# Expert weights and routing in pieces inside attention steps, and late routing between expert units

## The chip, the core and the metric

One core of one Trainium2 chip runs the kernel. The metric is the device time of one execution in microseconds; the times shown are medians of several runs. The engines are TensorE (matmuls and transposes into PSUM; PE in the profile, its weight loads PEld), VectorE (DVE), ScalarE (ACT), GpSimd (POOL) and the queue that issues transfers (SP). They run their own instruction streams and wait for one another on semaphores that the kernel sets by hand.

## What is computed

One decoder layer on 32 sequences of 64 tokens, width 128, in float32. Its three parts each end in a residual sum and a layer norm: a convolution over the sequence through Fourier transforms, a causal cross attention with 16 heads of 64, and a mixture of 32 experts with two shared ones. The last part, cut:

```python
scores = sigmoid(x @ gate_w.T)                    # [T, 32]
sc = scores + e_bias                              # used for choosing only
group_scores = top_k(sc.reshape(T, 8, 4), 2)[0].sum(-1)
masked = where(expert is in one of the 4 best groups, sc, 0)
topk_idx = top_k(masked, 6)[1]
topk_w = scores at topk_idx;  topk_w = 2.5 * topk_w / (topk_w.sum(-1) + 1e-20)
combine = zeros([T, 32]) with topk_w at topk_idx
h = square(relu(einsum('th,eih->tei', x, up_w))) * combine[:, :, None]
moe = einsum('tei,ehi->th', h, down_w)
shared = square(relu(x @ shared_up_w.T)) @ shared_down_w.T
out = layernorm(x + moe + shared)
```

## The kernel before

The 2048 tokens are 16 tiles (NT) of 128. Matmuls that need float32 accuracy are three matmuls on rounded parts: each operand is a high part and a low part (`hi`, `lo`; `lo` = value minus `hi`), and `split` (L1001 to L1003) issues hi*hi, lo*hi, hi*lo. ScalarE makes the high parts by a copy, GpSimd the low ones by a subtraction.

**Attention.** `att_steps` runs 16 steps and three more that drain the pipeline (LAGS = 3). Step n works on four tiles at once: on tile n the transposed context, the query products (in even steps, for two tiles), the scores and the mask; on n-1 the exponential, the sums and the value products; on n-2 the transposed softmax and the outputs of the heads; on n-3 the output product (L1152), the residual, the norm (`x2`) and its transpose. Steps 0 to 3 and the drain are straight code, steps 4 to 15 a loop with a body of four. On each engine the order within a step is the order in which `step` lists the work. In a step GpSimd does the lower part of the context (L395), two tiny norm operations (L400, L402), the softmax's normalization of n-1 (L407), its subtraction of the maximum for n (L431) and the lower part of x2 (L435). VectorE evicts query products with a bias (L851), values (L859), sums (L865), residual and statistics (L882 to L886), x2 (L875), mask (L909) and maximum (L911).

**Drain.** In the three drain steps TensorE transposes the 36 weight tiles (18 up, 18 down) from `up_nat` and `down_nat`, four to a PSUM bank (L1189); ScalarE evicts each bank twice (a plain copy, L562, and the rounded high part, L566), GpSimd subtracts (L425). Twelve tiles (EARLY_TILES) are routed there: TensorE's logits (L1100), ScalarE's sigmoid, GpSimd's bias, then 36 linked VectorE operations (`router_sums` to `router_parts`, L784 to L843), in which an operation mostly waits for the one before. The shares become three bfloat16 parts (`c3`), are transposed (L1216) and evicted to `comb_t`.

**Experts.** `ffn_steps` runs four groups (NG) of 512 tokens; a group is 18 units (NC): 16 of two experts each, two of the shared experts. Group 0 is straight code, groups 1 to 3 a loop. In unit c TensorE issues the up product (three matmuls), for c < 16 the spread of the token shares over the expert's rows (L1266), and with a lag of five units the down product (three matmuls, L1244 to L1246). ScalarE writes the relu (L599). VectorE multiplies it by the shares (`weighted`, L948), then by the relu again from PSUM (`inner`, L961). ScalarE rounds the result (L620), GpSimd makes its lower part (L458). PSUM: three banks for up products, three for shares, one for the down sum, one for turning back to tokens. VectorE adds x2 to the down sum at the fifth unit of the next group (L932), and four units on begin the statistics of the last norm. Between units 2 and 12 of group 0 VectorE routes the last four tiles (LATE_TILES), six bundles of about six operations.

Of the kernel before, what the change touches and what calls it, by code (L numbers as in the profile page):

```python
# [6 lines left out]
P = 128  # L7
# [36 lines left out]
EARLY_TILES = range(NT - TPG)  # L44
LATE_TILES = range(NT - TPG, NT)
# [40 lines left out]
def decoder(nc, const_cols, consts, x, ctx, mask, lam_re, lam_im, c_re, c_im, skip_d, ln_g, ln_b,  # L86
            wq, bq, wkv, bkv, wo, bo, gate_w, e_bias, up_w, down_w, sh_up, sh_down, out):
    with ExitStack() as stack:
# [39 lines left out]
        w_full = [att_a[:, i * 4 * P:(i + 1) * 4 * P] for i in range(4)]  # L128
        relu_sl = [att_a[:, i * TG:(i + 1) * TG] for i in range(3)]
        prod_sl = [att_a[:, (3 + i) * TG:(4 + i) * TG] for i in range(3)]  # L130

        att_b = sb("att_b", [P, IN_SLOTS * TG])
        inner_sl = [att_b[:, i * TG:(i + 1) * TG] for i in range(IN_SLOTS)]
# [6 lines left out]
        comb_t = att_d[0:3 * E, 0:NT * P // 2].bitcast(BF16)  # L140
        y_sb = att_d[:, NT * P // 2:NT * P // 2 + TG]
        fin = att_d[:, NT * P // 2 + TG:NT * P // 2 + 2 * TG].rearrange("p (j d) -> p j d", j=TPG)
# [11 lines left out]
        n_up = NC * P  # L154
        parts = sb("parts", [P, 4 * n_up + (IN_SLOTS + 3) * TG], F32R)
        T = NT * P
        x1t_hi, x1t_lo = parts[:, 0:T], parts[:, T:2 * T]
# [6 lines left out]
        up_hi, up_lo, dn_hi, dn_lo = (parts[:, i * n_up:(i + 1) * n_up].rearrange("p (c m) -> p c m", c=NC) for i in range(4))  # L164
        in_hi = [parts[:, 4 * n_up + i * TG:4 * n_up + (i + 1) * TG] for i in range(IN_SLOTS)]
        in_lo = [parts[:, 4 * n_up + (IN_SLOTS + i) * TG:4 * n_up + (IN_SLOTS + i + 1) * TG] for i in range(3)]
# [15 lines left out]
        up_nat, down_nat = sb("up_nat", [P, NC, D]), sb("down_nat", [P, NC * P])  # L182
        gate_nat, gate_t, eb_b = sb("gate_nat", [E, D]), sb("gate_t", [P, E]), sb("eb_b", [P, E])
        spread = u_sb[0:3 * E, 0:NT // 2, :].rearrange("p j d -> p (j d)").bitcast(BF16).rearrange("p (c a i) -> p c a i", c=NRC, a=2)
        r_1_sb = sb("r_1", [P, 4, len(EARLY_TILES)])
# [3 lines left out]
        n_e, n_g = len(EARLY_TILES) * E, len(EARLY_TILES) * G  # L189
        r_room = maskb[:, :, :].rearrange("p b k -> p (b k)")  # L190
        r_a = [r_room[:, 0:NT * E]] + [r_room[:, NT * E + i * n_e:NT * E + (i + 1) * n_e] for i in range(4)]
        r_room = att_d[:, 2 * T // 2:]
# [1115 lines left out]
```

## Time and profile before

| | us |
|---|---|
| three runs: median (lowest to highest) | 413.99 (412.45 to 415.39) |
| the profiled execution, its own time | 415.41 |
| its span, first to last instruction | 413.6 |
| PE busy | 355.7 (86%) |
| DVE busy | 302.2 (73%) |
| POOL busy | 239.7 (58%) |
| ACT busy | 216.3 (52%) |

All durations come from that one profiled execution, on a clock that starts with its first instruction. A row of a timeline gives start, duration, engine, line, operation, output and inputs, a count where several are merged, and in brackets how long the engine idled before it and what ended that. Consecutive matmuls overlap in the records, so the distance between starts is what one costs. A tile named `att_d` or `maskb` in a row of the routing is only the memory that it reuses.

### The profile page before, as it was taken

How to read it: one execution, taken by the hardware profiler on the slowest of the kernel's cores; microseconds unless marked ns; L12 is line 12 of the kernel's file. 1: busy time of each engine (PE TensorE's matmuls, PEld its weight loads, DVE VectorE, ACT ScalarE, POOL GpSimd, SP SyncE). 2: the span in 40 equal slices, each digit the busy share in tenths (PEclk: the TensorE clock that was granted, in tenths of full speed). 3: DMA queues.
4: the chain of work that ended last, by engine and by line, in shares of the span. 5: the costliest groups of instructions: out<-in, count | busy, mean ns of one | idle time of the engine just before them, and what ended most of it. 6: DMA issues, size and time to landing. Idle time of an engine off the chain costs nothing.

```text
span 413.6 us, 9988 instructions
## 1 busy us (share of the span) xinstructions
PE 355.7 (86%) x3665; PEld 289.6 (70%) x3665; DVE 302.2 (73%) x621; ACT 216.3 (52%) x448; POOL 239.7 (58%) x265
## 2 busy tenths in 40 slices
PE   0499687999999999999999967577779999999991
PEld 0345576899989999998999957445456776776760
DVE  3869767567666767666766568789998898888861
ACT  3444556453543546353544375363537687686771
POOL 0499826363535355462535476634448797897891
PEclk9999898999999999999999968868989999999997
DMA  3991000000000000000000000000000000000000
GB/s 91 362 266 28 7 8 8 8 8 4 11 5 10 6 6 6 6 0 0 0 0 0 2 0 2 0 2 0 0 1 1 2 1 25 0 16 9 0 25 25
DMA packets 11835, 9.86 MB, mean 24 GB/s; under 512 B 1401, under 2 KB 10402, under 8 KB 11810
## 3 DMA queue, kind: packets, MB, share of 16 engines
q1 hardware_dynamic: 11810, 9.53, 8.1%
q8 instruction: 15, 0.25, 0.2%
q14 instruction: 10, 0.08, 0.1%
HBM read 8.48 MB, written 1.05 MB: 23 GB/s over the span
## 4 chain that ended last, share of the span: by engine, by line
PE 44%; DVE 24%; POOL 14%; issue 8%; ACT 6%; DMA 1%; SPq 1%; DVEq 0%; POOLq 0%; ACTq 0%
PE psum L1001 6%; PE psum L1002 5%; PE psum L1003 5%; POOL att_a L431 5%; POOL att_a L407 4%; PE psum L1152 4%; PE psum L1174 4%; PE psum L1244 3%; DVE att_a L948 3%; PE psum L1245 3%; PE psum L1246 3%; PE psum L1266 2%; ACT att_a L546 2%; DVE cst L865 2%; PE psum L1032 2%
## 5 line engine op out<-in xcount | busy, mean ns | idle before, releaser
L458 POOL TENSOR_TENSOR parts<-att_b,parts 128x512 fp32r<-128x512 f32 x72 | 92.0, 1291 | 38.1 <-ACT parts L620 30.1
L599 ACT ACTIVATE att_a<-psum 128x512 f32<-128x512 f32 x72 | 42.9, 599 | 35.1 <-PE psum L1003 34.3
L1001 PE MATMUL psum<-parts 128*128 (+2 forms) x160 | 52.4, 328 | 4.2 <-ACT att_d L527 3.1
L961 DVE SCALAR_TENSOR_TENSOR att_b<-psum,att_a 128x512 f32<-128x512 f32 x72 | 49.4, 691 | 4.0 <-ACT att_a L599 0.9
L948 DVE TENSOR_TENSOR att_a<-psum,att_a 128x512 f32<-128x512 f32 x64 | 44.0, 688 | 11.0 <-ACT att_a L599 7.1
L620 ACT ACTIVATE parts<-att_b 128x512 fp32r<-128x512 f32 x72 | 44.9, 625 | 11.1 <-DVE att_b L961 11.1
L1002 PE MATMUL psum<-parts 128*128 (+2 forms) x160 | 49.8, 311 | 0.0
L1003 PE MATMUL psum<-parts 128*128 (+2 forms) x160 | 49.7, 310 | 0.0
L431 POOL TENSOR_TENSOR att_a<-att_a,cst 128x1024 f32<-128x1024 f32 x16 | 30.5, 1904 | 32.0 <-DVE cst L911 32.0
L400 POOL TENSOR_TENSOR lnst<-lnst,eps 128x1 f32<-128x1 f32 x16 | 3.0, 189 | 72.2 <-DVE lnst L886 72.2
L1244 PE MATMUL psum<-parts 128*128 128x512 f32 x72 | 40.1, 556 | 1.5 <-POOL parts L458 0.8
L1001 PE MATMUL psum<-x2t_hi,parts 128*128 (+1 forms) x72 | 31.8, 442 | 10.2 <-DVE att_b L961 10.2
L1152 PE MATMUL psum<-wo_sb,att_c 128*128 128x128 f32 x256 | 34.6, 293 | 6.1 <-ACT x2t_hi L576 6.1
L1152 PEld LDWEIGHTS psum<-wo_sb,att_c 128*128 128x128 f32 x256 | 33.7, 207 | 7.8 <-ACT att_c L571 6.4
L1174 PE MATMUL psum<-ctxt,att_d 128*64 128x64 f32 x1024 | 36.4, 225 | 2.7 <-ACT parts L537 1.1
L553 ACT ACTIVATE att_b<-psum 128x1024 f32<-128x1024 f32 x16 | 16.4, 1024 | 41.2 <-PE psum L1160 41.2
L1174 PEld LDWEIGHTS psum<-ctxt,att_d 128*64 128x64 f32 x1024 | 32.5, 138 | 7.3 <-issue 5.1
L571 ACT ACTIVATE att_c<-psum 128x512 f32<-128x512 f32 x32 | 19.1, 613 | 35.2 <-PE psum L1199 35.2
L1001 PEld LDWEIGHTS psum<-parts 128*128 128x128 f32 x160 | 31.8, 199 | 6.6 <-ACT att_d L527 4.4
L1003 PEld LDWEIGHTS psum<-parts 128*128 128x128 f32 x160 | 31.5, 197 | 1.4
L851 DVE TENSOR_TENSOR att_d<-psum,g_b 128x512 f32<-128x512 f32 x32 | 21.6, 677 | 14.9 <-PE psum L1003 14.9
L1002 PEld LDWEIGHTS psum<-parts 128*128 128x128 f32 x160 | 31.8, 199 | 0.7
(203 smaller groups left out, 843.3 us busy)
## 6 DMA issues: line engine op xcount, KB each, us to landing
x_sb<-x SPq DMA_DIRECT2D x4, 256.0 KB, 6.3
ctx<-ctx SPq DMA_DIRECT2D x16, 64.0 KB, 1.8
out<-att_d SPq DMA_DIRECT2D x4, 256.0 KB, 2.3
cst<-consts SPq DMA_DIRECT2D x1, 560.0 KB, 6.6
att_a<-L_xattn_Wq SPq DMA_DIRECT2D x1, 512.0 KB
att_a<-L_xattn_Wkv SPq DMA_DIRECT2D x1, 512.0 KB
att_c<-L_xattn_Wkv SPq DMA_DIRECT2D x1, 512.0 KB, 6.6
bv_b<-L_xattn_bkv SPq DMA_DIRECT2D x1, 512.0 KB, 8.0
```

Of the source, the lines that this page charges most:

```text
L431: tt(m, m, over(st[:, 0, :], [P, H, S], 2), ALU.subtract).then_inc(pool_sub, 1)
L458: tt(in_lo[c % 3], inner_sl[c % IN_SLOTS], f32(in_hi[c % IN_SLOTS]), ALU.subtract).then_inc(pool_inlo, 1)
L599: activation(relu_sl[c % 3], bank(H_BANKS[c % 3]), ACT.Relu).then_inc(act_relu, 1)
L620: activation(in_hi[c % IN_SLOTS], inner_sl[c % IN_SLOTS], ACT.Copy).then_inc(act_inhi, 1)
L948: tt(prod_sl[c % 3], bank(SHARE_BANKS[c % 3]), relu_sl[c % 3], ALU.mult).then_inc(dve_prod, 1)
L961: stt(inner_sl[c % IN_SLOTS], bank(H_BANKS[c % 3]), 0.0, once, ALU.max, ALU.mult).then_inc(dve_inner, 1)
L1001: mm(out, w[0], v[0], start=True, stop=False)
L1002: mm(out, w[1], v[0], start=False, stop=False)
L1003: return mm(out, w[0], v[1], start=False, stop=True)
L1152: last = mm(res, ot[t3.two][:, c, :], wo_sb[:, c, :], start=c == 0, stop=c == HP - 1)
L1174: last = mm(bank(2 + b)[(h % 2) * S:(h % 2 + 1) * S, (h // 2) * S:(h // 2 + 1) * S], zq[:, 2 * (s % 2) + b, h, :], ctxt[t.slot][:, b * S:( ...
L1244: mm(bank(DOWN), dn_hi[:, c, :], in_hi[c % IN_SLOTS], start=c == 0, stop=False)
```

## The change

All loops over steps and groups become straight code. `weights` and routing are cut up and placed:

- Weight tiles form ten groups (WEIGHT_GROUPS, up to four tiles each); groups 0 to 4 are turned in steps 5 to 9, 5 and 6 in steps 14 and 15, 7 to 9 in drain steps 16 and 17 (WEIGHTS_AT). They use bank 6, which the context's transpose uses at the start of each step. ScalarE's plain copy goes back over the natural weights (`nat`).
- The tiles are routed in three turns (`routings`): tiles 0 to 3 in steps 8 to 11, 4 to 7 in steps 12 to 15, and the last eight together between units 14 of group 0 and 16 of group 1. `router(k)` is a generator with 19 pieces of mostly two or three operations. The sigmoid becomes an exponential on ScalarE, plus one on GpSimd and a reciprocal on VectorE.
- The drain steps hold units 0 to 8 of group 0 (DRAIN_UNITS). Until unit 12 only two banks each serve up products and shares; later three.
- For odd units of the 16 routed ones in ROUTING_LATE (units 14 to 34, counted through) ScalarE squares its relu and VectorE makes one product instead of two.

```diff
-EARLY_TILES = range(NT - TPG)
-LATE_TILES = range(NT - TPG, NT)
-        def att_steps(eng, step):
-            for s in range(ATT_SLOTS):
-                step(0, s)
-            with eng.Fori(1, NT // ATT_SLOTS) as q:
...
+        def att_steps(step):
+            for n in range(NT + LAGS):
+                step(n // ATT_SLOTS, n % ATT_SLOTS)
+        WEIGHT_GROUPS = ((0, 4), (4, 4), (8, 2), (10, 4), (14, 4), (18, 4), (22, 4), (26, 4), (30, 4), (34, 2))
+        WEIGHTS_AT = {5: (0,), 6: (1,), 7: (2,), 8: (3,), 9: (4,), 14: (5,), 15: (6,), 16: (7, 8), 17: (9,)}
+        def units_of(unit, n, half):
+            for c in range(DRAIN_UNITS[2 * (n - NT) + half], DRAIN_UNITS[2 * (n - NT) + half + 1]):
+                unit(0, c)
+        MARKS_LATE, LOGITS_LATE, ROUTE_LATE = (0, 9), (0, 12), (0, 13)
+        ROUTING_LATE = range(14, NC + 17)
+        DRAIN_UNITS = (0, 1, 2, 3, 5, 7, 9)
+        SHARE_UNITS = {2: (1, 16), 3: (1, 17)}
+        def squared(g, c):
+            return g * NC + c in ROUTING_LATE and c % 2 == 1 and c < NRC
+        def h_bank(g, c):
+            return (0, 1)[c % 2] if g == 0 and c < 12 else (0, 1, 4)[c % 3]
...
         @block.gpsimd
+            def scores(k):
+                w = routings[k]
+                pool.wait_ge(act_sig, k + 1)
+                tt(w.val(2), w.val(2), one_col[:, 0:1].unsqueeze(2).broadcast_to([P, w.nt, E]), ALU.add).then_inc(pool_plus1, 1)
+                pool.wait_ge(dve_score, k + 1)
+                tt(w.val(1), w.val(0), over(eb_b[:, :], [P, w.nt, E], 1), ALU.add).then_inc(pool_biased, 1)
+            def weights_rest(k):
+                n, count = WEIGHT_GROUPS[k]
+                pool.wait_ge(act_whi, 2 * k + 2)
+                tt(weight(n, count, 1), nat[:, n:n + count, :].rearrange("p c m -> p (c m)"), f32(weight(n, count, 0)), ALU.subtract).then_inc(pool_wlo, 1)
             def unit(g, c):
...
                 tt(in_lo[c % 3], inner_sl[c % IN_SLOTS], f32(in_hi[c % IN_SLOTS]), ALU.subtract).then_inc(pool_inlo, 1)
+                if (g, c) == ROUTE_LATE:
+                    scores(2)
+            def step(q, s):
+                if q * ATT_SLOTS + s in (8, 12):
+                    scores(q - 2)
...
+                weights_of(n, 0, weights_rest)
+                weights_of(n, 1, weights_rest)
                 if t.live:
                     m, st = sm[t.slot].rearrange("p h b k -> p (h b) k"), stat[t.slot]
                     pool.wait_ge(dve_max, t.n(1, 1))
...
         @block.scalar
+            def route(k):
+                w = routings[k]
+                act.wait_ge(pe_lg, k + 1)
+                if k:
+                    act.wait_ge(dve_r, k * N_ROUTER)
+                activation(w.val_ap[2], bank(7)[:, 4 * P - w.nt * E:4 * P], ACT.Exp, scale=-1.0).then_inc(act_sig, 1)
+            def unit(g, c):
+                act.wait_ge(pe_h, g * NC + (c + 1))
+                if squared(g, c):
+                    activation(relu_sl[c % 3], bank(h_bank(g, c)), ACT.Relu).then_inc(act_once, 1)
+                    act.wait_ge(act_once, once.next())
+                    activation(relu_sl[c % 3], relu_sl[c % 3], ACT.Square).then_inc(act_relu, 1)
...
         @block.vector
+            def router(k):
+                w = routings[k]
+                val, grp, one = w.val, w.grp, w.one
+                dve.wait_ge(pool_plus1, k + 1)
+                nc.vector.reciprocal(w.val_ap[0], w.val_ap[2]).then_inc(dve_score, 1)
+                yield
+                dve.wait_ge(pool_biased, k + 1)
...
+                yield from best(w, TOPK, E, val(3), val(4), val(5), val(6), val(7))
+                then(tt(val(4), val(0), val(3), ALU.mult))
+                then(red(one(2), val(4), AX.X, ALU.add))
+                yield
...
+            def some_routing(n, count):
+                if 8 <= n < NT:
+                    for _ in range(count):
+                        next(routers[n // TPG - 2], None)
+            def squares_weighted(g, c):
...
+                tt(inner_sl[c % IN_SLOTS], bank(share_bank(g, c)), relu_sl[c % 3], ALU.mult).then_inc(dve_inner, 1)
             def unit(g, c):
+                if squared(g, c):
+                    squares_weighted(g, c)
...
+                if g * NC + c in ROUTING_LATE:
+                    next(routers[2], None)
             def step(q, s):
                 if t.live and s % 2 == 0:
+                    some_routing(n, 1 + s // 2)
                     queries(1)
+                    some_routing(n, 1)
                     queries(3)
+                    some_routing(n, 1)
...
                 if t1.live:
                     values()
+                some_routing(n, 2 - s % 2)
...
+                some_routing(n, 1)
                 if t3.live:
                     x2()
+                if n >= NT:
+                    units_of(unit, n, 0)
...
+                if n in (11, 15):
+                    some_routing(n, 30)
+                if n >= NT:
+                    units_of(unit, n, 1)
         @block.tensor
+                if n == NT:
+                    pe.wait_ge(act_whi, 14)
+                    shares(1)
...
+                    if n - 1 in WEIGHTS_AT:
+                        pe.wait_ge(act_whi, 2 * WEIGHTS_AT[n - 1][-1] + 2)
                     tr(bank(6)[:, 0:P], ctx_sl[t.slot][:, :], ident).then_inc(pe_ctxt, 1)
...
+                weights_of(n, 0, weights_turned)
+                if n >= NT:
+                    units_of(unit, n, 0)
...
                     pe.wait_ge(dve_x2, t3.n(1, 1))
+                    if routed_at(n) is not None:
+                        logits(routed_at(n))
                     tr(bank(7)[:, 2 * P:3 * P], x2_sl[t3.two][:, :], ident).then_inc(pe_x2t, 1)
+                weights_of(n, 1, weights_turned)
+                if n >= NT:
+                    units_of(unit, n, 1)
```

`weights_of(n, part, do)` calls `do` for the weight groups of step n; `routed_at` gives turn 0 in step 7 and turn 1 in step 11; `some_routing` calls the next pieces of the turn of step n. In `unit` on TensorE the late logits are issued in unit 12 of group 0, the shares of groups 2 and 3 in units 16 and 17 of group 1, behind a wait for the last routing operation.

## Rows read from the trace of the kernel before

**Rows 1.** Busy time by stage: stretch, length, busy time of each engine, clock, DMA

```profile
95.40:229.00 133.60, 131.43 (x2159) 122.21 (x2157) 90.78 (x162) 60.28 (x131) 61.41 (x69) 1.00 0.02 4
229.00:261.80 32.80, 24.09 (x263) 22.56 (x264) 22.37 (x67) 19.86 (x46) 19.60 (x30) 0.84 0.01 1
261.80:320.10 58.30, 45.71 (x175) 30.56 (x176) 52.50 (x96) 28.11 (x52) 32.00 (x29) 0.86 0.00 1
320.10:349.60 29.50, 29.30 (x130) 21.04 (x128) 25.20 (x45) 21.33 (x42) 24.56 (x23) 1.00 0.03 10
```

**Rows 2.** Chain that ended last: start, length, work; sums of groups 0 and 1

```profile
320.14 0.69 DVE att_d L932
...
349.56 0.69 DVE att_d L932
```

**Rows 3.** Timeline of TensorE: step 14, then logits and weights of the drain

```profile
213.50 1.95 PE L1152 MATMUL psum<-wo_sb,att_c 128*128 128x128 f32 x16
...
216.25 2.33 PE L1174 MATMUL psum<-ctxt,att_d 128*64 128x64 f32 x64
218.51 1.91 PE L1199 MATMUL psum<-att_b,v 64*64 64x64 f32 x64
...
230.84 2.76 PE L1100 MATMUL psum<-gate_t,x2t 128*128 128x32 f32 x24
...
236.18 1.47 PE L1189 MATMUL psum<-cst,up_nat 128*128 128x128 f32 x12
```

**Rows 4.** The page's costliest groups: busy time, mean ns, idle before

```profile
L458 POOL TENSOR_TENSOR parts<-att_b,parts 128x512 fp32r<-128x512 f32 x72 | 92.0, 1291 | 38.1 <-ACT parts L620 30.1
L599 ACT ACTIVATE att_a<-psum 128x512 f32<-128x512 f32 x72 | 42.9, 599 | 35.1 <-PE psum L1003 34.3
...
L961 DVE SCALAR_TENSOR_TENSOR att_b<-psum,att_a 128x512 f32<-128x512 f32 x72 | 49.4, 691 | 4.0 <-ACT att_a L599 0.9
L948 DVE TENSOR_TENSOR att_a<-psum,att_a 128x512 f32<-128x512 f32 x64 | 44.0, 688 | 11.0 <-ACT att_a L599 7.1
```

**Rows 5.** Timeline of GpSimd at the start of step 14

```profile
206.81 1.90 POOL L431 TENSOR_TENSOR att_a<-att_a,cst 128x1024 f32<-128x1024 f32 x1 [1.11 <-DVE cst L911]
...
209.09 0.47 POOL L395 TENSOR_TENSOR parts<-ctxt,parts 128x128 fp32r<-128x128 f32 x1
```

**Rows 6.** Timeline of VectorE at the start of step 14

```profile
205.50 1.22 DVE L911 TENSOR_REDUCE cst<-att_a 128x16 f32<-128x1024 f32 x1
207.41 0.69 DVE L851 TENSOR_TENSOR att_d<-psum,g_b 128x512 f32<-128x512 f32 x1 [0.68 <-PE psum L1003]
208.85 0.69 DVE L851 TENSOR_TENSOR att_d<-psum,g_b 128x512 f32<-128x512 f32 x1 [0.75 <-PE psum L1003]
```

**Rows 7.** Timeline of VectorE: sizes of reciprocals and of a routing operation

```profile
211.30 0.25 DVE L869 RECIPROCAL cst<-cst 128x16 f32<-128x16 f32 x1
...
287.12 0.29 DVE L784 TENSOR_TENSOR att_d<-maskb,bv_b 128x128 f32<-128x128 f32 x1
...
299.69 0.18 DVE L833 RECIPROCAL r<-r 128x4 f32<-128x4 f32 x1
```

**Rows 8.** Timeline of VectorE: routing of four tiles in group 0

```profile
274.53 1.27 DVE L808 TENSOR_TENSOR att_d<-maskb 128x32 f32<-128x32 f32 x1
...
280.13 1.11 DVE L793 TENSOR_SCALAR r<-r 128x4 f32<-128x4 f32 x1
281.27 1.23 DVE L794 TENSOR_TENSOR att_d<-att_d,r 128x32 f32<-128x32 f32 x1
282.53 0.19 DVE L795 TENSOR_TENSOR att_d<-att_d 128x32 f32<-128x32 f32 x1
...
304.69 1.31 DVE L843 CAST bv_b<-att_d 128x128 bf16<-128x128 f32 x1
```

**Rows 9.** Timeline of GpSimd beside the routing of group 0

```profile
279.91 2.54 POOL L458 TENSOR_TENSOR parts<-att_b,parts 128x512 fp32r<-128x512 f32 x2 [1.55 <-PE psum L1246]
```

**Rows 10.** Timeline of TensorE: scores of step 2, in straight code

```profile
75.88 2.34 PE L1174 MATMUL psum<-ctxt,att_d 128*64 128x64 f32 x64
```

More of the change, by code:

```diff
@@ L202, in sems @@
+        routings, first_tile = (four, four, eight), (0, TPG, 2 * TPG)
+        one_col = sb("one_col", [P, 1])
         def sems(names):
@@ L622, in tail @@
+            att_steps(step)
             def tail():
@@ L778, in best_cut @@
[L778 to L781 removed]
+            def best_cut(w, n_best, src, n, gt, tie):
+                for j in range(w.nt):
+                    last = nc.vector.max(w.eight[:, j, :], src[:, j, :])
                 then(last)
[L783 removed]
+                yield
+                cut = w.eight[:, :, n_best - 1].unsqueeze(2).broadcast_to([P, w.nt, n])
@@ L828, in router_shares @@
[L828 to L843 removed]
+                yield
@@ new lines, in plus_x2, with final_stats @@
+            def plus_x2(g):
+                dve.wait_ge(pe_down, g * NC + NC)
+                tt(y_sb, bank(DOWN), x2t[:, bass.ds(g * TG, TG)], ALU.add).then_inc(dve_y, 1)
+            def final_stats(g, tiles):
+                dve.wait_ge(pe_fin, g + 1)
+                for j in tiles:
+                    nc.vector.bn_stats(fst[:, j, :], bank(FIN)[:, j * P:(j + 1) * P])
+                dve.drain()
+                for j in tiles:
+                    nc.vector.bn_aggr(fmv[:, j, :], fst[:, j, :]).then_inc(dve_fmv, 1)
@@ new lines, in inner @@
+            def inner(g, c):
+                if c < NRC:
+                    dve.wait_ge(dve_prod, products.n)
+                    once = prod_sl[c % 3]
+                else:
+                    dve.wait_ge(act_relu, g * NC + (c + 1))
+                    once = relu_sl[c % 3]
+                if some(g * NC + (c + 1 - IN_SLOTS)):
+                    dve.wait_ge(pool_inlo, g * NC + (c + 1 - IN_SLOTS))
+                stt(inner_sl[c % IN_SLOTS], bank(h_bank(g, c)), 0.0, once, ALU.max, ALU.mult).then_inc(dve_inner, 1)
@@ L1161, in step, with weights_turned @@
                     last.then_inc(pe_at, 1)
+                def weights_turned(k):
+                    if t.live:
+                        pe.wait_ge(act_ctxt, t.n(2, 2))
+                    elif k:
+                        pe.wait_ge(act_whi, 2 * k)
+                        pe.wait_ge(act_ct, 2)
+                    if k == 0:
+                        pe.wait_ge(act_gate, 1)
+                    first, count = WEIGHT_GROUPS[k]
+                    for i in range(count):
+                        last = tr(bank(6)[:, i * P:(i + 1) * P], nat[:, first + i, :], ident)
+                    last.then_inc(pe_wffn, 1)
+                weights_of(n, 0, weights_turned)
+                if n >= NT:
+                    units_of(unit, n, 0)
                 if t.live:
```

688 lines of the change are left out of this document (327 added, 361 removed).

## The prediction

> **What bounds the kernel now.** I read the busy times by stage first, then the chain of work that ended last, then the timelines of one attention step and of the first expert group, engine by engine.
>
> The stage view [rows 1] shows three regimes. In the attention loop TensorE is busy 131.4 of 133.6 us at full clock: there the kernel is as long as what TensorE issues. In the drain behind it (229.0 to 261.8) TensorE is busy 24.1 of 32.8 us and the granted clock falls to 0.84: the last tiles' softmax and norm chains, 36 weight transposes with their rounding and the routing of twelve tiles follow one another. In the first expert group (261.8 to 320.1) VectorE is busy 52.5 of 58.3 us: it routes the last four tiles between the units. A later group takes 29.42 us from its sum to the next one's [rows 2], with TensorE busy nearly throughout: 1.63 us a unit, and 0.233 for each of its 124 matmuls of 512 columns (0.5 us goes to four transposes). At that rate drain and first group hold well over 30 us that TensorE doesn't need, and the change goes for these.
>
> **Pieces in the attention steps.** 26 of the 36 weight tiles are transposed in steps 5 to 9, 14 and 15; twelve took 1.47 us [rows 3], so 0.12 each and 3.1 us. Logits of eight tiles: 2.76 us for twelve tiles [rows 3], 1.8 us. Four share transposes 0.5, the gate's 0.2. TensorE is the bound in this stretch, so all 5.6 us count. ScalarE's two roundings of a weight group (two passes of 0.6 [rows 4]) fall into its wait between the transposed softmax and the outputs of the heads; TensorE needs their bank only at the next step's first transpose, behind 2.26 us of scores and 1.91 of outputs [rows 3]. GpSimd's subtraction of 1.29 [rows 4] goes between its two softmax passes, where it waits for VectorE's maximum. Both I cost at nothing; without that cover a weight group would cost up to 1.3, over the seven groups 9 us.
>
> Routing of tiles 0 to 7 is cut into 19 pieces a turn, one or two at a time where VectorE waits. Two places are not covered. At steps 8 and 12 the first piece, a reciprocal, waits for GpSimd's plus-one, and that stands behind GpSimd's subtraction of the step before: 206.81 + 1.90, the lower part of x2 and then 0.46 for itself, 209.6 [rows 5]. VectorE would be free at 206.7; behind the waiting piece stand its query eviction (207.41 now) and, for it, TensorE's sixth query product. 128 columns of reciprocal: 0.18 at 4 and 0.25 at 16 columns [rows 7] give 6 ns a column, 0.9 us. So the eviction ends at 211.2; TensorE wants it at about 209.3, as three products of 0.72 [rows 6] lie between. With the evictions behind it I take 2.2 us, twice, and just under half a microsecond at steps 10 and 14 for pieces that wait for the subtraction's end: 5.3 us; bounds 0 (slack takes it) and 9 (each VectorE delay in full). Step 16, which TensorE enters at 229.0 now [rows 1], starts at 229.0 + 5.6 + 5.3 = 239.9.
>
> **The drain with nine units in it.** TensorE's work: value products 6 x 0.233 = 1.4; output product and softmax transposes of steps 16 and 17, 2 x 2.75, one more output product 1.95; outputs of the heads 2 x 1.91 [all rows 3]; ten weight tiles 1.2; shares 0.5; x2 transposes 0.4; the first four matmuls of nine units 8.4; four down products 2.8. That is 26.0. Ahead of it TensorE waits for the shares of tiles 4 to 7, whose last two pieces VectorE flushes behind step 15's maximum, beside GpSimd's subtraction: some 3.2 us. For waits between the chains, with only two banks for the units, I add 1.5. So 30.7 us; bounds 26.0 (all waits hidden) and 36.0 (the drain's 32.8 of now plus the 3.2). Unit 9 starts at 270.6. Units 9 to 13 are 5 x 1.63 and the late logits 1.8, so unit 14 starts at 280.6. Its up product 0.84, relu 0.60, product and inner 0.69 each [rows 4] and handovers: VectorE is done with it at 283.6.
>
> **The eight late tiles.** This is the part that decides. VectorE now pays 1.38 a unit against TensorE's 1.63. On odd units ScalarE squares its relu and VectorE makes one product, 0.69. ScalarE has room: two relus, a square and two roundings are 3.0 of the 3.26 us of two units.
>
> The first piece waits for GpSimd's plus-one, which stands behind the lower half of unit 13, which waits for ScalarE's rounding of unit 13, which is queued behind relu and square of unit 15: 0.6 + 0.6 + 1.29 + 0.7 and handovers, 3.3 us after inner 14. Behind it on VectorE stand the next products, and TensorE waits for their banks three units on. A reciprocal of 256 columns by the same slope: 1.7 (bounds 0.42, a plain pass, and 1.7). Together 5.0 us: 288.6.
>
> Units 15 to 32 hold the other 18 pieces. A 128-column operation takes 0.29 [rows 7] and one of 512 columns 0.69 [rows 4], so 256 take 0.42 (64 of them 0.22), and the pieces sum to 12.6 us with their links. Eight plain units 8 x 1.38 and ten short ones (squared, or shared experts) 10 x 0.69: 17.9. Sum and statistics of group 0: 25.2 - 16 x 1.38 - 2 x 0.69 = 1.7 [rows 1, 4]. On top come stalls. Beside GpSimd's pass a 4-column scalar operation took 1.11 us and a 32-column product 1.23, the next one 0.19 [rows 8], and the two long ones end where GpSimd's two passes end [rows 9]: a routing operation that begins inside a pass waits for its end, up to 1.29. The Trainium skill, page Advanced Engine Details and Errata, section VectorE Performance Modes, states such a rule: the second Vector port is shared with GpSimd, and the two block each other. By it the trace agrees, with 1.11 against 0.19; taken at its widest it gives the time of rival (d), by the rows it is the sum below.
>
> How often? Where VectorE is the bound, GpSimd's pass of a unit begins some 0.7 us after that unit's inner and lasts to 2.0. A plain unit's piece is mostly through before; a squared unit's comes 1.34 after the inner before it and waits the remaining 0.66. Nine times 0.66 and 3 us for the long pieces: 9 us. Bounds 0 and 18 x 1.29 = 23.
>
> Sum: 288.6 + 12.6 + 17.9 + 1.7 + 9 = 329.8. TensorE stands at the shares of group 2, which want the last piece; then two shares 1.1 and units 35 to 40, 9.6 us: the sum of group 1 at 340.5, where it is 349.56 now [rows 2]. What follows is the same work, so the span loses 9.1 us and is 404.5. The profiled execution took 415.41, 1.8 over its span of 413.6, so 406.3 in its terms; against the runs' median, 413.99, it is 404.9. I forecast 405.
>
> **Rivals.** (a) The forecast, VectorE the bound in units 14 to 32: 397 to 409.5. Chance 0.50.
> (b) The pieces slip past GpSimd's passes: stalls 2 instead of 9, start waits half (2.6 and 1.6 less), so 394; with every term at its lower bound it would go on to some 380. For it: GpSimd gets its input later when VectorE is late. Against: in group 0 nearly every pass beside routing cost VectorE something (c). Chance 0.19, 385 to 397.
> (c) The stalls stay as in group 0 now, where eleven operations from 274.53 to 304.69 [rows 8] took 9.6 us more than their short twins, beside two passes for each of six bundles: 0.8 to 0.9 a pass, 18 x 0.9 = 16, 7 more than I take: 412, no change that can be told. Chance 0.18, 409.5 to 418.
> (d) Slower, by the port: both operations of a piece wait, 0.92 and 1.04 more as in the two long rows at 280 [rows 8], 35 us instead of 9: 431. It ends slower where stalls pass 22 us. Against: two in a row need GpSimd's passes back to back, which come only where its queue has fallen behind. Chance 0.08.
> (e) The straight-line code must be fetched for every step where a loop ran. TensorE's 4316 records of twelve steps [rows 1] come from a third of the code now, so 2,900 are new, 3,400 with the groups, 27 times a block of scores (128 records). Were each lengthened by half, 1.2 us, it makes 32 us: 437; it ends slower from 0.85 us each. Against it: steps 0 to 3 are straight already, and a block of scores took 2.34 us there and 2.33 in the loop [rows 10, 3]. Chance 0.05. The Trainium skill, same page, section ISA Cache, gives TensorE an instruction cache of 128 KB in lines of 256 instructions; that a missing line costs time here, the two rows just named don't bear out.
>
> **Numbers.** About 1% is what a measurement of this kernel can tell from no change, so faster is below 409.9 and slower above 418.1. Faster: (b) and nearly all of (a), 0.68. Within 1%: (c) and the rest of (a), 0.20. Slower: (d) and (e), 0.12 or so. The range from 390 to 415 leaves out those two and the ends of (b) and (c).
>
> **What would show it.** Right: step 16's value products start near 240; TensorE's new stalls at steps 8 and 12 stand on VectorE's query eviction; nine units run before the last x2 transposition; units 14 to 32 take some 46 us, short routing operations being stretched to GpSimd's ends; from the sum of group 1 on the sums lie 29.4 apart. Wrong: that stretch at 1.63 a unit (then b), or score blocks longer than 2.4 us in the steps that were a loop (then e). The prediction fails most easily in the 9 us of stalls and in the drain's 30.7.

## The result, and the profile after

The changed kernel took 410.07 us (median of four runs) beside 414.69 for the kernel before on the same chip: a ratio of 0.9896, 95% interval 0.9862 to 0.9931. So it is faster, by about 1%, where 2.2% was forecast; the prediction's own line for "faster" was 409.9. Timed again beside the first experiments it took 410.79 beside 414.11, a ratio of 0.9915 (0.9888 to 0.9942). The gain is 3.3 to 4.6 us; 9.1 were forecast. One of the first four executions took 454.01 us at a mean granted clock of 0.748, and the ratio is of the other three, at 409.53 to 410.43.

Busy time by stage of the kernel after, with the columns of [rows 1]: step 16 up to unit 9, units 9 to 13, units 14 to 32, the tail up to the sum of group 1, and one later group:

```profile
237.90:270.80 32.90, 28.12 (x264) 22.79 (x265) 20.40 (x39) 20.11 (x41) 18.06 (x22) 0.90 0.00 1
270.80:283.60 12.80, 12.80 (x65) 9.61 (x64) 9.57 (x14) 7.79 (x15) 10.16 (x12) 1.00 0.01 3
283.60:331.00 47.40, 36.56 (x136) 24.23 (x135) 40.81 (x86) 28.31 (x52) 28.02 (x26) 0.89 0.00 1
331.00:344.00 13.00, 12.87 (x55) 9.44 (x56) 8.84 (x14) 8.74 (x17) 8.50 (x7) 0.87 0.07 21
344.00:373.30 29.30, 29.25 (x130) 21.04 (x129) 25.01 (x45) 21.19 (x41) 24.52 (x23) 1.00 0.03 10
```

The drain and the first group are no longer two stages of 32.8 and 58.3 us [rows 1]; the sum of group 1 comes at 343.98 (last row of VectorE's timeline below) instead of 349.56 [rows 2]. Units 9 to 13 and the later group run at full clock with TensorE busy throughout. The other three stretches show a granted clock of 0.87 to 0.90. TensorE's timeline after shows where, at the start of step 16 and behind unit 33:

```profile
237.51 0.33 PE L1386 MATMUL psum<-cst 128*128 128x128 f32 x1
241.57 0.63 PE L1193 MATMUL psum<-ident,cst 128*96 128x128 bf16 x4 [3.73 <-DVE cst L916]
241.96 0.78 PE L1084 MATMUL psum<-parts 128*128 128x512 f32 x1
242.53 0.63 PE L1085 MATMUL psum<-parts 128*128 128x512 f32 x1
242.96 0.63 PE L1086 MATMUL psum<-parts 128*128 128x512 f32 x1
...
244.66 2.70 PE L1328 MATMUL psum<-wo_sb,att_c 128*128 128x128 f32 x16
...
331.13 0.40 PE L1193 MATMUL psum<-ident,v 128*96 128x128 bf16 x4 [2.34 <-DVE v L916]
331.33 0.56 PE L1084 MATMUL psum<-x2t_hi,parts 128*128 128x512 f32 x1
331.69 0.63 PE L1085 MATMUL psum<-x2t_hi,parts 128*128 128x512 f32 x1
332.12 0.63 PE L1086 MATMUL psum<-x2t_lo,parts 128*128 128x512 f32 x1
...
335.40 0.58 PE L1221 MATMUL psum<-parts 128*128 128x512 f32 x1
335.82 0.40 PE L1222 MATMUL psum<-parts 128*128 128x512 f32 x1
336.05 0.39 PE L1223 MATMUL psum<-parts 128*128 128x512 f32 x1
```

Read the distances of starts. Behind each wait a matmul of 512 columns costs 0.43 us (242.53 to 242.96, 331.69 to 332.12) where it costs 0.23 at the end of the list (335.82 to 336.05), and the output product takes 2.70 where [rows 3] has 1.95. The granted clock is 0.50 from 242.5 to 245.5 and from 332 to 335: the lower of its two levels, 1.2 GHz instead of 2.4, for about four microseconds each time.

VectorE's timeline after, from unit 14 on, with the first routing piece and the longest operations of two others:

```profile
282.90 0.69 DVE L970 SCALAR_TENSOR_TENSOR nat<-psum,att_d 128x512 f32<-128x512 f32 x1
286.91 1.75 DVE L877 RECIPROCAL u_sb<-u_sb 128x256 f32<-128x256 f32 x1 [3.32 <-POOL u_sb L461]
...
289.50 1.36 DVE L884 TENSOR_TENSOR u_sb<-u_sb 128x128 f32<-128x128 f32 x1 [0.29 <-POOL u_sb L463]
290.79 1.35 DVE L885 TENSOR_TENSOR u_sb<-u_sb 128x128 f32<-128x128 f32 x1
...
301.19 1.23 DVE L865 TENSOR_SCALAR v<-v 128x8 f32<-128x8 f32 x1
302.45 1.27 DVE L866 TENSOR_TENSOR v<-v 128x64 f32<-128x64 f32 x1
...
311.77 0.69 DVE L948 TENSOR_TENSOR nat<-psum,att_d 128x512 f32<-128x512 f32 x1 [1.12 <-ACT att_d L615]
...
330.69 0.29 DVE L916 CAST v<-wo_sb 128x256 bf16<-128x256 f32 x1
...
343.98 0.68 DVE L932 TENSOR_TENSOR att_d<-psum,x2t 128x512 f32<-128x512 f32 x1
```

GpSimd's timeline beside it:

```profile
286.26 0.61 POOL L461 TENSOR_TENSOR u_sb<-u_sb,one_col 128x256 f32<-128x256 f32 x1
288.74 0.73 POOL L463 TENSOR_TENSOR u_sb<-u_sb,eb_b 128x256 f32<-128x256 f32 x1 [1.87 <-DVE u_sb L877]
289.42 2.57 POOL L486 TENSOR_TENSOR parts<-nat,parts 128x512 fp32r<-128x512 f32 x2
```

L884 and L885, 0.29 us of work each, begin inside the two passes that GpSimd runs from 289.42 to 291.99 and end with them, within 0.2 us. A scalar operation on 8 columns takes 1.23. From the first reciprocal to the last piece there are eleven such operations, together 9.0 us over the shortest time of the same operation in any run: the picture of [rows 8, 9], forecast at 9. The start wait (3.3 forecast, 3.32) and the long reciprocal (1.7, 1.75) are as forecast too.

### The profile page after: what moved, and what is told of

It reads as the page before. It is cut to its first block, busy times and chain, and to the rows that moved or that the text cites. A ratio compares the mean times of both kernels' runs of the same rounds, so it can differ in the third digit from the quotient of the medians.

```text
span 407.9 us, 9343 instructions
## 1 busy us (share of the span) xinstructions
PE 351.7 (86%) x3665; PEld 285.1 (70%) x3665; DVE 302.1 (74%) x649; ACT 219.8 (54%) x450; POOL 238.1 (58%) x266
## 4 chain that ended last, share of the span: by engine, by line
PE 48%; DVE 28%; POOL 9%; ACT 7%; issue 5%; DMA 1%; SPq 1%; DVEq 0%; ACTq 0%; POOLq 0%
PE psum L1084 6%; PE psum L1085 6%; PE psum L1086 6%; PE psum L1368 5%; PE psum L1328 5%; POOL att_a L523 3%; PE psum L1221 3%; DVE cst L1012 3%; DVE cst L1066 3%; PE psum L1223 3%; PE psum L1222 3%; PE psum L1245 2%; PE psum L1336 2%; DVE att_a L1064 2%; PE psum L1379 2%
## 5 line engine op out<-in xcount | busy, mean ns | idle before, releaser
L486 POOL TENSOR_TENSOR parts<-nat,parts 128x512 fp32r<-128x512 f32 x48 | 61.9, 1302 | 19.1 <-ACT parts L639 13.7
L1084 PE MATMUL psum<-parts 128*128 128x256 f32 (+1 forms) x160 | 52.7, 329 | 9.6 <-DVE att_d L998 6.2
L617 ACT ACTIVATE att_d<-psum 128x512 f32<-128x512 f32 x63 | 37.7, 598 | 29.0 <-PE psum L1086 28.2
L1086 PE MATMUL psum<-parts 128*128 128x256 f32 (+1 forms) x160 | 49.9, 312 | 0.0
L1085 PE MATMUL psum<-parts 128*128 128x256 f32 (+1 forms) x160 | 49.9, 312 | 0.0
L956 DVE TENSOR_TENSOR att_d<-psum,att_d 128x512 f32<-128x512 f32 x55 | 37.9, 690 | 15.6 <-ACT att_d L617 15.4
L523 POOL TENSOR_TENSOR att_a<-att_a,cst 128x1024 f32<-128x1024 f32 x16 | 30.5, 1909 | 22.3 <-DVE cst L1066 22.3
L486 POOL TENSOR_TENSOR parts<-att_b,parts 128x512 fp32r<-128x512 f32 x24 | 30.9, 1294 | 12.4 <-ACT parts L639 12.4
L1084 PE MATMUL psum<-x2t_hi,parts 128*128 128x512 f32 x72 | 31.8, 442 | 6.4 <-DVE att_b L970 3.3
L1328 PEld LDWEIGHTS psum<-wo_sb,att_c 128*128 128x128 f32 x256 | 31.9, 196 | 1.7 <-issue 0.4
L639 ACT ACTIVATE parts<-nat 128x512 fp32r<-128x512 f32 x48 | 29.9, 622 | 4.4 <-DVE nat L948 2.5
L513 POOL TENSOR_TENSOR att_a<-att_a,cst 128x1024 f32<-128x1024 f32 x16 | 30.5, 1904 | 2.9 <-DVE cst L1016 2.9
L1328 PE MATMUL psum<-wo_sb,att_c 128*128 128x128 f32 x256 | 32.0, 279 | 0.0
```

Of the source, the lines that this page charges most:

```text
L486: tt(in_lo[c % 3], inner_sl[c % IN_SLOTS], f32(in_hi[c % IN_SLOTS]), ALU.subtract).then_inc(pool_inlo, 1)
L513: tt(m, m, over(st[:, 3, :], [P, H, S], 2), ALU.mult).then_inc(pool_norm, 1)
L523: tt(m, m, over(st[:, 0, :], [P, H, S], 2), ALU.subtract).then_inc(pool_sub, 1)
L617: activation(relu_sl[c % 3], bank(h_bank(g, c)), ACT.Relu).then_inc(act_relu, 1)
L639: activation(in_hi[c % IN_SLOTS], inner_sl[c % IN_SLOTS], ACT.Copy).then_inc(act_inhi, 1)
L956: tt(prod_sl[c % 3], bank(share_bank(g, c)), relu_sl[c % 3], ALU.mult).then_inc(dve_prod, 1)
```

## The experiments

Of each experiment's profile two distances are given where they decide: from the first late reciprocal to the end of the last late piece (the stretch), and from there to the sum of group 1 (the tail). The comparison for all of them is the re-timed kernel, with 43.9 us and 13.0 us. Times that are "less" or "more" are by the medians, against its 410.79. The runs stood on four chips, and each ratio is to the kernel before on the same chip; where the ratios say something else than the medians, both are given.

**The changed kernel again.**

> The changed kernel once more, unaltered, on the chip that runs the next three, so that they are read against it and not against another day's. Every theory: ratio to the kernel before 0.985 to 0.994, a span of about 408 us, TensorE waiting 3.7 us for the shares of tiles 4 to 7 at the start of step 16 and then working at half clock for some 4 us.

410.79 us; span of the profiled execution 409.7. All as expected; the span is 1.8 longer than in the first profile, and it is the early steps that differ: step 2's values are evicted at 75.00 here and at 73.18 in the first profile, although nothing differs between the two programs. In the fifteen profiles of changed kernels the distance between the evictions of steps 1 and 2 is 13.4 us nine times and 14.8 six times; in the profile of before it is 14.7. So 1.4 us of the 5.7 between the first two profiles are not the change's.

**GpSimd's pass nearly gone.**

```diff
-  tt(in_lo[c % 3], inner_sl[c % IN_SLOTS], f32(in_hi[c % IN_SLOTS]), ALU.subtract)
+  w = 8 if g * NC + c in ROUTING_LATE else TG
+  tt(in_lo[c % 3][:, 0:w], inner_sl[c % IN_SLOTS][:, 0:w], f32(in_hi[c % IN_SLOTS][:, 0:w]), ALU.subtract)
```

> GpSimd's lower part of the units 14 to 34 of the first two groups is taken over 8 of 512 columns, so its pass there shrinks from 1.29 us to next to nothing; the rest of the lower part keeps old values, and that part of the result is left out. Every other instruction stays. Theory 1 (VectorE's short routing operations are held to the end of GpSimd's pass): the operations that took 0.79 to 1.54 us go back to 0.06 to 0.29, units 15 to 32 lose some 9 us of VectorE's time, and the time falls by 7 to 10 us. Rival (the long times are VectorE's own, between operations that wait for one another's results): they stay, and the time changes by less than 1.5 us, which is what shorter waits of the down products may bring.

400.13 us, ratio 0.965 (0.9596 to 0.9703): 10.7 less, a little over the 7 to 10 expected. VectorE's timeline of this run, the piece that stands at 301.19 above:

```profile
299.22 0.16 DVE L866 TENSOR_SCALAR v<-v 128x8 f32<-128x8 f32 x1
299.41 0.23 DVE L867 TENSOR_TENSOR v<-v 128x64 f32<-128x64 f32 x1
```

No operation is stretched any more, and the stretch is 35.1 us, 8.8 shorter, which is the sum of the eleven. The tail fell to 11.4 as well, at full clock, which was not expected. Theory 1 holds: VectorE sets the pace there and pays for GpSimd's passes.

**Plus-one earlier.**

```diff
+  if (g, c) == ROUTE_LATE:
+      scores_first(2)
   pool.wait_ge(act_inhi, g * NC + (c + 1))
   ...
   if (g, c) == ROUTE_LATE:
-      scores(2)
+      scores_rest(2)
```

> GpSimd's plus-one for the late turn is put ahead of unit 13's lower half instead of behind it; nothing else moves. Theory 1 (units 14 to 32 are VectorE's, so a wait of VectorE is paid in full): the 3.3 us that the first reciprocal waits go down to below 0.7, unit 13's lower part and its down products come 0.5 us later, and the time falls by 2.6 to 3.3 us. Rival (the wait is slack, because TensorE or GpSimd's chain of lower parts sets the pace of these units): the reciprocal starts earlier, but the last piece ends where it did, near 331, and the time changes by less than 1 us.

408.08 us (0.984, 0.9808 to 0.9872): 2.7 less. VectorE's timeline of this run:

```profile
286.87 1.75 DVE L885 RECIPROCAL u_sb<-u_sb 128x256 f32<-128x256 f32 x1 [1.04 <-POOL u_sb L464]
```

The wait went from 3.31 in the re-timed kernel's profile to 1.04, and the sum of group 1 follows by 2.2 us (345.82 to 343.62): on the path. It did not go below 0.7, because the plus-one now stands behind the lower part of unit 12.

**Shares of tiles 4 to 7 later.**

```diff
-  if n == NT:
-      pe.wait_ge(act_whi, 14)
-      shares(1)
   ...value products, output product, softmax transposes of step 16
+  if n == NT:
+      pe.wait_ge(act_whi, 14)
+      shares(1)
   weights_of(n, 0, weights_turned)
```

> The shares of tiles 4 to 7 are transposed behind step 16's softmax transposes instead of at its very start, on TensorE and on ScalarE alike. Theory 1 (TensorE's wait for them is on the path, and the granted clock falls behind it): the 3.7 us wait and the 2.2 us of value and output products at half clock both go, part of them returns as waiting for the softmax of step 16, so 3.5 to 5.9 us less. Rival (the drain is as long as the chains of the last tiles, and the wait hides behind these): the wait moves to the next chain, and the time changes by less than 1 us.

405.78 us (0.9807, 0.9766 to 0.9848): 5.0 less, but the six executions fall into two groups: spans of 402.9 to 404.2 at a mean granted clock of 0.965 to 0.981 four times, and 408.0 and 408.1 at 0.957 and 0.961. The profiled one is of the second group. Its TensorE timeline:

```profile
242.73 0.39 PE L1195 MATMUL psum<-ident,cst 128*96 128x128 bf16 x4
244.57 0.63 PE L1349 MATMUL psum<-cst,nat 128*128 128x128 f32 x4 [1.46 <-ACT u_sb L608]
245.73 0.50 PE L1086 MATMUL psum<-x2t_hi,parts 128*128 128x512 f32 x1 [0.53 <-DVE v L1008]
...
246.84 3.27 PE L1381 MATMUL psum<-att_b,v 64*64 64x64 f32 x64
...
251.60 0.63 PE L1087 MATMUL psum<-x2t_hi,parts 128*128 128x512 f32 x1
252.03 0.63 PE L1088 MATMUL psum<-x2t_lo,parts 128*128 128x512 f32 x1
```

The wait of 3.7 us is gone and two of 1.46 and 0.53 have come, and behind these the outputs of the heads take 3.27 us instead of 1.91 [rows 3], up to matmuls 0.43 apart at 252: some six microseconds of work at the lower level. So moving the wait is worth about 1 us or about 5. That the difference is the clock's is not shown: none of the four faster executions was profiled, and the mean clocks of the two groups lie close (0.965 beside 0.961).

**No squares on ScalarE.**

```diff
-  return g * NC + c in ROUTING_LATE and c % 2 == 1 and c < NRC
+  return False
```

> ScalarE squares no relu: VectorE makes two products of 0.69 us in the nine odd units from 15 to 31 as well. Theory 1 (VectorE sets the pace of units 14 to 32): 9 x 0.69 = 6.2 us more, less what short operations then stall less behind GpSimd: 3.5 to 6.5 us more. Rival (TensorE at its lowered clock, or GpSimd's chain of lower parts, sets the pace): less than 1.5 us more.

411.63 us (0.9917, 0.9894 to 0.9941): no change, against theory 1. The added products that lie before the last piece are eight and not the nine expected (unit 17 is a shared expert's and was never squared), 5.5 us, and the stretch is only 0.8 longer (44.7). VectorE's timeline of this run, at the same piece:

```profile
302.57 0.16 DVE L865 TENSOR_SCALAR v<-v 128x8 f32<-128x8 f32 x1
302.76 0.23 DVE L866 TENSOR_TENSOR v<-v 128x64 f32<-128x64 f32 x1
```

The second product covers the rest of GpSimd's pass. Six operations are stretched instead of eleven, 5.6 us instead of 8.8, and the waits of 1.7 us, for ScalarE's square most of all (1.12 at L615 above), are gone too: 3.2 + 1.7 = 4.9 of the 5.5. The rival named other reasons for "no change", so this run alone settled nothing between ScalarE and GpSimd.

**No pass and no squares.** Both edits above.

> GpSimd's lower part over 8 of 512 columns in the units 14 to 34 (the rest of that part of the result is left out), and no relu squared by ScalarE. Theory 1 (the squares saved VectorE 6.2 us, and the routing pieces lost it again, waiting for GpSimd's pass 0.66 us longer each): with no pass to wait for, the squares are worth their price, so 4 to 6.2 us above the 400.1 of the same kernel with squares. Rival (squares bring nothing because VectorE then waits for ScalarE, or because TensorE sets the pace): within 1.5 us of it.

404.19 us (0.9728, 0.9682 to 0.9775), 4.1 above the run with squares and without passes, or 3.2 by the two ratios; the stretch is 39.4 against 35.1. So where GpSimd doesn't run beside them the squares are worth 3.2 to 4.3 of the 5.5 us that they take from VectorE, at the lower edge of the 4 to 6.2 expected or below it; in the changed kernel nearly all of it is what the routing then waits.

**The pass in halves, and in quarters.**

```diff
-  tt(in_lo[c % 3], inner_sl[c % IN_SLOTS], f32(in_hi[c % IN_SLOTS]), ALU.subtract).then_inc(pool_inlo, 1)
+  w = TG // (2 if g * NC + c in ROUTING_LATE else 1)          # 4 in the second kernel
+  for i in range(0, TG, w):
+      last = tt(in_lo[c % 3][:, i:i + w], inner_sl[c % IN_SLOTS][:, i:i + w], f32(in_hi[c % IN_SLOTS][:, i:i + w]), ALU.subtract)
+  last.then_inc(pool_inlo, 1)
```

> GpSimd's lower part of the units 14 to 34 is taken in two instructions of 256 columns instead of one of 512; nothing else changes. Theory 1 (a short operation of VectorE waits for the end of the GpSimd instruction that runs, and not for GpSimd's work to run out): the routing operations are held at most 0.65 us at a time, the 9 us of stalls go to about half, and the time falls by 3 to 5 us. Rival (VectorE is let in only when GpSimd pauses, and two halves stand back to back): stalls as before, and GpSimd's chain longer by what an instruction costs to start; no change, or up to 1.5 us more.

> The same in four instructions of 128 columns. Theory 1: at most some 0.35 us at a time, so stalls of 2 to 3 us and 5 to 7 us less than the changed kernel, unless the starts of four instructions make the lower part itself late. Rival: as with two.

Halves: 408.95 us (0.9878, 0.9834 to 0.9922). Quarters: 403.23 us (0.9739, 0.9698 to 0.9779). VectorE's timeline with halves, then with quarters, at the same piece:

```profile
302.98 0.72 DVE L868 TENSOR_SCALAR v<-v 128x8 f32<-128x8 f32 x1
303.73 0.22 DVE L869 TENSOR_TENSOR v<-v 128x64 f32<-128x64 f32 x1
```

```profile
300.43 0.43 DVE L868 TENSOR_SCALAR v<-v 128x8 f32<-128x8 f32 x1
300.89 0.44 DVE L869 TENSOR_TENSOR v<-v 128x64 f32<-128x64 f32 x1
```

GpSimd's timeline with quarters beside it, eight instructions for two units:

```profile
299.94 3.40 POOL L488 TENSOR_TENSOR parts<-nat,parts 128x128 fp32r<-128x128 f32 x8 [0.33 <-ACT parts L642]
```

One instruction of GpSimd is what VectorE waits for: with halves the operation takes 0.72 instead of 1.23, with quarters 0.43 (a quarter is 3.40 / 8 = 0.43). Neither theory foresaw the count, though. With halves 18 operations are stretched where there were eleven, and the sum is 8.3 us instead of 8.8; with quarters 17, and 3.7 us. Theory 1 has the unit of waiting right and the gain of the halves wrong (3 to 5 us expected, 1.8 measured): the stretch is 0.8 shorter with halves and 5.1 with quarters. The rest of both gains is the tail, 11.4 us at full clock instead of 13.0. With halves that is not GpSimd's doing by any row here, for TensorE's wait ahead of the tail is longer than in the changed kernel, 2.88 us instead of 2.34, and the matmuls behind it are 0.23 apart all the same. TensorE's timeline with halves:

```profile
331.93 0.40 PE L1196 MATMUL psum<-ident,v 128*96 128x128 bf16 x4 [2.88 <-DVE v L919]
...
332.45 0.39 PE L1088 MATMUL psum<-x2t_hi,parts 128*128 128x512 f32 x1
332.68 0.39 PE L1089 MATMUL psum<-x2t_lo,parts 128*128 128x512 f32 x1
```

So the length of a wait alone doesn't tell whether the clock falls behind it.

**Work in the waits.**

```diff
+  pe.wait_ge(dve_v, t2.n(2, 1))
+  for i in range(15):
+      mm(bank(0), wv_hi[:, 0:P], wv_hi[:, 0:512], start=True, stop=True)
   shares(1)                                     # and 16 of 256 columns ahead of shares(2)
```

> TensorE computes during its two long waits instead of standing: 15 products of 512 columns ahead of the shares of tiles 4 to 7, 16 of 256 columns ahead of those of group 2, into banks that are overwritten next; their results are left out. The waits stay, only what TensorE does in them changes. Theory 1 (the granted clock falls behind the wait, and the work after it is then paid at the lower level): value and output products of step 16 and the units 34 and 35 run at 0.233 us a matmul instead of 0.43, 2.2 and 1.8 us less, 3 to 4.5 us in all. Rival (what the drain and the tail of the first groups lose is the waits alone): no change within 1 us, or somewhat longer where the added products outlast the wait.

406.57 us (0.9795, 0.9747 to 0.9844): 4.2 less by the medians, 5.0 by the ratios. TensorE's timeline of this run:

```profile
238.53 3.69 PE L1277 MATMUL psum<-parts 128*128 128x512 f32 x15
242.44 0.42 PE L1193 MATMUL psum<-ident,cst 128*96 128x128 bf16 x4 [0.22 <-DVE cst L916]
242.67 0.48 PE L1084 MATMUL psum<-parts 128*128 128x512 f32 x1
242.99 0.39 PE L1085 MATMUL psum<-parts 128*128 128x512 f32 x1
243.22 0.40 PE L1086 MATMUL psum<-parts 128*128 128x512 f32 x1
...
244.15 1.95 PE L1333 MATMUL psum<-wo_sb,att_c 128*128 128x128 f32 x16
```

The shares come when they came, 4.0 us after the start of the last transpose of x2 (4.1 in the re-timed kernel), but the matmuls behind them are 0.23 apart and the output product takes 1.95; from 240 to 250 the granted clock is 1.00 where the re-timed kernel has 0.66. From the eviction of step 15's values to the reciprocal it is 2.1 us shorter than there, and the tail is 11.4 instead of 13.0: 3.7 us in this pair of profiles. The waits end where they did and only TensorE's work in them was changed, so this is the price of the lower clock behind them.

**Routing behind the query evictions.**

```diff
-  some_routing(n, 1 + s // 2)
+  some_routing(n, s)
   queries(1)
-  some_routing(n, 1)
+  some_routing(n, s // 2)
   queries(3)
   ...
-  some_routing(n, 1)
+  some_routing(n, 1 + s % 2)
```

> At steps 8 and 12 no routing piece stands ahead of the query evictions any more; what was there goes behind them and into the last place of the odd steps. Theory 1 (the first reciprocal, waiting for GpSimd's plus-one, holds up the query evictions, and TensorE behind them): steps 8 and 12 shrink from 16.3 and 17.5 us towards 15, so 2.5 to 4 us less, with the waits of TensorE on the query eviction at those steps gone. Rival (GpSimd is behind anyway and the delay moves to the mask and maximum of the next step): steps 8 and 12 get shorter and steps 9 and 13 longer by as much, less than 1 us in all.

408.66 us (0.9859, 0.9831 to 0.9887): 2.1 less. From the value eviction of step 7 to that of step 8 it is 15.8 us instead of 17.2, from step 11 to 12 17.1 instead of 18.3, and the other distances are unchanged within 0.15. Theory 1, somewhat smaller than the 2.5 to 4 expected.

**Together.**

> The three edits of plus-one, shares and routing behind the query evictions together. Theory 1 (they stand at three places of one path, and each wait taken away stays away): the sum of the three runs alone, 2.7 + 5.0 + 2.1, so 8.5 to 11 us below the changed kernel and about 401 us. Rival (they uncover one another: with the drain shorter, the late turn waits for its logits, or units 9 to 13 for lower parts): 5 to 7 us, about 405.

> The three edits together, and TensorE computing in its waits: 8 products of 512 columns behind the shares of tiles 4 to 7, 16 of 256 columns ahead of those of group 2, their results unused. Theory 1 (the three together gave 405.4 and not 401 because TensorE's clock still fell behind the 2.1 us of waits that are left in step 16, from 245 to 252, and behind those of group 2): both half-clock stretches go, 3.5 and 2 us, so 399 to 402. Rival (the three uncover waits of one another, and the clock's loss lies under these): 403 to 405.5.

> All of these: plus-one, shares, routing behind the query evictions, work in the two waits, and the lower part in halves. Theory 1 (four causes at different places of one path): the kernel before that with the gain of the halves taken off, 395 to 399. Rival (with less stalled routing, units 14 to 32 are TensorE's, 1.63 us each): the halves bring less than 2 us here, 399 or more.

> Plus-one, shares, routing behind the query evictions, work in the two waits, and the lower part of the units 14 to 34 in quarters. Theory 1 (the quarters took 5.1 us out of the stretch from the first reciprocal to the last piece; the 2 us behind it are already won by the work in the wait): 399.6 less 5, so 393 to 396. Rival (with shorter waits elsewhere GpSimd, whose lower part takes 1.7 us in quarters where a unit takes 1.63 of TensorE, becomes the bound): 397 or more.

The three edits of plus-one, shares and query evictions: 405.39 us (0.9769, 0.9722 to 0.9816), not 401: the rival's time, though not by the waits it named. TensorE's timeline of this run:

```profile
242.84 0.63 PE L1357 MATMUL psum<-cst,nat 128*128 128x128 f32 x4 [1.46 <-ACT u_sb L616]
...
245.48 3.32 PE L1389 MATMUL psum<-att_b,v 64*64 64x64 f32 x64
```

It is the slow case of the moved shares again; the four executions took nearly the same (spans 403.1 to 403.8). With work in the waits (8 products of 512 columns at the place of the 1.46, 16 of 256 ahead of the shares of group 2) it took 399.58 (0.9665, 0.962 to 0.9711), as theory 1 had it: 5.8 less by the medians, 4.3 by the ratios, from work that nobody uses. With halves besides, 398.91 (0.9655, 0.9607 to 0.9703): the halves brought 0.7 here, on the same chip, as the rival had it. With quarters 396.71 (0.9545, 0.9501 to 0.959), just outside theory 1's 393 to 396 and short of the rival's 397; the quarters brought 2.9 by the medians and 5.0 by the ratios, so the time doesn't decide between the two. The stretch got 4.2 us shorter by them (43.3 to 39.2), where it was 5.1 alone, and the tail 0.6 longer (12.0), because the 16 unused products now outlast the shorter wait: TensorE doesn't idle ahead of these shares any more. This last kernel, 4.5% faster than the kernel before and 3.4% (by the medians) faster than the changed one, is the best version found.

## Why the prediction was wrong

The sign and the shape were right; the size was not. By its own steps:

- **Pieces in the attention steps**, 5.6 + 5.3 = 10.9 us forecast. From the value eviction of step 2 to that of step 15 the re-timed kernel takes 156.75 us and the kernel before 147.09: 9.7 us more. The sum is near, its parts less so. TensorE's waits in steps 8, 10, 12 and 14, nearly all on VectorE's query evictions, are 1.3, 1.7, 2.1 and 1.6 us, 6.8 beside 1.2 in the kernel before; 2.2 had been put at steps 8 and 12 and under half a microsecond at 10 and 14. At step 10, and likewise at 14, a product of 32 columns ahead of the query eviction is held until GpSimd's subtraction ends (1.83 us from 163.26 in the re-timed kernel, beside GpSimd's 163.13 to 165.04). So the agreement of the stalls' sum is in part luck.
- **Straight-line code** (rival e): blocks of scores take 2.08 to 2.38 us in the steps that were a loop, against 2.33 and 2.34 [rows 3, 10]. No cost seen. (Its limit of 0.85 us a block was worked out wrongly: from 405 to 418.1 are 13.1 us, over 27 blocks 0.49.)
- **The drain**, 30.7 forecast, 32.9 measured: here is the failed step. "TensorE's work: value products 6 x 0.233 = 1.4", the output product at 1.95 and so on were costed at the rate of full clock, one line ahead of the sentence that puts a wait of 3.2 us in front of them. The wait came (3.73; in the re-timed kernel a cast held behind GpSimd's subtraction, 1.81 us at 240.65 instead of 0.23, makes 1.6 of it), and behind it the six products took 2.7 us instead of 1.4 and the output product 2.7 instead of 1.95. The kernel before had shown it: 0.84 granted in its drain [rows 1].
- **Units 9 to 14, first piece**: 10.0, 3.0, 3.3 and 1.7 us forecast, 9.9, 2.9, 3.32 and 1.75 measured.
- **Units 15 to 32**, 41.2 forecast, 42.3 measured. The 9 us of stalls were 9.0, and taking GpSimd's pass away gave back 8.8 in the stretch. The mechanism is as forecast, the exact sum in part luck: nine waits of 0.66 in squared units and 3 us for the long pieces were forecast, eleven of 0.2 to 1.1 came, and by the run without squares the squares' share is 3.2. The 1.7 us in which VectorE waits, mostly for ScalarE's squares, were not in the sum; ScalarE's room had been counted as a rate (3.0 of 3.26 us), not as an order. That the squares, counted as eight products fewer (5.5 us), would largely be paid for by stalls of their own stood in the working ("comes 1.34 after the inner ... waits the remaining 0.66", nine times) without being drawn out of it.
- **The tail**, "two shares 1.1 + units 35 to 40, 9.6": 10.7 forecast, 13.0 measured. The same failed step for the most part: TensorE waits 2.34 us for the last piece and then works at the lower level; in the runs at full clock the tail takes 11.4.
- **After the sum of group 1**: 64.0 us forecast, 63.9 measured (343.98 to 407.9).

So the mis-sized term is TensorE's work behind its waits: 2.1 us in the drain and 1.6 in the tail by the profiles, of the 4.5 to 5.8 us by which the gain fell short (9.1 forecast, 3.3 to 4.6 measured). The run with work in the waits shows it: by the medians the clock alone is worth 4.2 us, and that kernel stands at 406.6, beside a forecast of 405. What is left is the 1.1 us of units 15 to 32 and 0.7 of the tail; on the other side stand 1.2 us that the attention steps cost less than forecast. The first pair of profiles hides part of it, because the early 1.4 us happened to fall on the side of the change.

Of the rivals, (c) came nearest in time (412), and 410.07 lies in its range and not in that of (a); but it had the wrong cause: the stalls it asked for, 16 us, did not come. (d) is refuted by the size of the stalls, (b) by their being there at all.

The Trainium skill, page SBUF — State Buffer, section Who interferes with whom, says that VectorE and GpSimd share a pair of SBUF ports as an exclusive lock, that whoever issues first holds it for the whole instruction, and that a VectorE instruction with two SBUF inputs contends with a GpSimd instruction that reads SBUF, casts and scalar operations can, and reductions never do. (The section that the prediction cites states its rule for VectorE's two-port modes; the products held here come under the two inputs.) The runs agree: held back here are products of two SBUF tensors, a scan, scalar operations and a cast; no reduction, no MAX8 and no reciprocal is; and the time held back shrinks with the length of GpSimd's instruction, 1.23, 0.72 and 0.43 us. The number held back grows at the same time, from 11 to 18 and 17.

## What to carry to other kernels

Cost what stands behind a wait of TensorE at the clock that the row behind such a wait shows, not at the busy rate; the waits of 3.7 and 2.3 us cost some 2 us more behind each of them here, and unused products in the waits gave that back, though behind one of 2.9 us nothing was lost. Where VectorE does short operations on SBUF beside long passes of GpSimd, shorten GpSimd's instructions well below the gap between VectorE's operations, or the short ones pay; relieving VectorE elsewhere (the squares) only moved it earlier into the same pass here. Gains found one at a time on one path don't simply add up: three edits of 2.7, 5.0 and 2.1 us gave 5.4 together, and with the work in the waits, 4.2 alone, 11.2 of the sum of 14.0. Look where the clock falls after each edit.

## What the runs showed that was not expected

- A wait of 1.46 us and one of 0.53 just behind it were enough to bring TensorE to the lower level for some six microseconds in the profiled run with moved shares, while four of its six executions kept a higher mean clock and ended 4 to 5 us earlier. A wait of 2.88 us in the run with halves was followed by full clock, one of 2.34 in the changed kernel by the lower level. What decides was not found.
- Between the value evictions of steps 1 and 2 lie 13.4 us in some executions and 14.8 in others, in code that is the same in all these kernels. What decides was not tried.
- Not every GpSimd instruction holds VectorE back. In the run with quarters a power of 4 columns runs on GpSimd for 1.02 us, and a product of two SBUF tensors, 256 columns wide, that begins and ends inside it (at 322.37, between 321.88 and 322.90) takes its usual 0.41.
- GpSimd's pass costs 1.29 us whole, 1.45 in halves and 1.72 in quarters when undisturbed, so cutting it is cheap beside what VectorE gains.
